# A transformer layer on one core: the weight-chunk cast moved within a group, one order for every step of the projection stage, and the residual rows made in one VectorE pass without the mean's term

### What does this kernel compute?

```python
x = x + LN(attention(LN(x), w_qkv, w_out, b_out))       # 16 heads of 16, rotary positions, softmax
x = x + LN(shared(x') + moe(x'))                        # x' = LN(x)
# shared(x') = (silu(x' sfc1^T) * (x' sfc2^T)) sfc3^T,  hidden width 512
# logits = x' gate_w^T (16 experts); top 2 of them, softmax over the two
# moe(x') = sum over the two experts of weight * silu(x' w1[e]^T) w2[e]^T, hidden width 128
```

### What does the change do?

In the attention, ScalarE casts the weight chunk in round 6 of a group instead of round 0, and GpSimd subtracts it as the last work of a group. In the second stage, odd and even steps get one order on every engine, the turned operand of odd batches (all but the last) gets a third buffer in a part of the weights' tile, the last expert weights are loaded after the gate of a late batch, and both scatters of a batch stand in one step. ScalarE's scaled projection (with the mean's term as bias, to O) and GpSimd's addition of O to X are replaced by one VectorE operation, X = projection * rstd + X. The mean's term, mean * rstd of each row, is kept in `shift`; the second norm takes it off with the row's own mean, and the last norms subtract `shift` from their bias.

```diff
             b = (G + 6) // NG
             if G % NG == 3 and b < B:
                 rotated(b, 2)
-            if chunk_at(G - 1) is not None:
-                c = chunk_at(G - 1)
-                pool.wait_ge(chunk_high, c + 1)
-                nc.gpsimd.tensor_tensor(chunk[:, :], chunk[:, :], chunk_hi[:, :].bitcast(F32), ALU.subtract).then_inc(chunk_low, 1)
             if 0 <= G + 1 < NGT:
                 max_split(G + 1)
...
+            if chunk_at(G - 1) is not None:
+                c = chunk_at(G - 1)
+                pool.wait_ge(chunk_high, c + 1)
+                nc.gpsimd.tensor_tensor(chunk[:, :], chunk[:, :], chunk_hi[:, :].bitcast(F32), ALU.subtract).then_inc(chunk_low, 1)
...
-            if r == 0 and chunk_at(G - 1) is not None:
+            if r == 6 and chunk_at(G - 1) is not None:
                 c = chunk_at(G - 1)
                 act.wait_ge(chunk_in, 16 * (c + 1 + c // (CHUNKS - 1)))
                 nc.scalar.copy(chunk_hi[:, :], chunk[:, :]).then_inc(chunk_high, 1)
...
+        spare = weights[:, (W2 + E * D - 2 * N) // P:(W2 + E * D) // P, :, :].rearrange("p a k r -> p (a k r)").rearrange("p (k c n) -> p k c n", k=2, c=DC)
+        t_hi.append(spare[:, 0, :, :])
+        t_lo.append(spare[:, 1, :, :])
...
-                xt, ot = [("xt", s - 1, c) for c in range(DC)], [("ot", s + 1, c) for c in range(DC)]
-                late = [("rank", s - 2, 0), ("gate", s - 1, 0)]
-                order += (xt + ot + late if s % 2 else xt + late + ot) + [("l", s - 1, 0)]
+                order += [("rank", s - 2, 0), *[("xt", s - 1, c) for c in range(DC)], ("gate", s - 1, 0), *[("ot", s + 1, c) for c in range(DC)], ("l", s - 1, 0)]
...
+            i = 0 if b % 2 == 0 else 2 if b < B - 1 else 1
...
             if kind == "ot":
                 if b > 0:
                     engine.wait_ge(proj_s, 2 * b)
-                if b % 2 and b > 1:
+            elif b == B - 1:
+                engine.wait_ge(proj_s, 2 * B)
+            else:
+                if b > 1:
                     engine.wait_ge(gate_s, b - 1)
-            elif b % 2:
-                engine.wait_ge(proj_s, 2 * min(b + 2, B))
-            elif b > 0:
-                engine.wait_ge(gate_s, b - 1)
-                engine.wait_ge(g_s, b // 2 * SC)
+                if b % 2 == 0 and b > 0:
+                    engine.wait_ge(g_s, b // 2 * SC)
...
+                if b == B - 1:
+                    sp.wait_ge(gate_s, B - 2)
...
                 nc.gpsimd.tensor_tensor(rstd[:, :], vareps[:, :], halves[:, :], ALU.pow).then_inc(pow_s, 1)
-
-            def add_rows(s):
-                pool.wait_ge(z1_s, (s + 1) * QT)
-                nc.gpsimd.tensor_tensor(tiles(X, s), tiles(X, s), tiles(O, s), ALU.add).then_inc(x1_s, 1)
...
             for s in range(LAST + 1):
-                scatter(s - 3, 1, 0)
                 if live(s):
                     first_scale(s)
-                scatter(s - 3, 1, 1)
-                if live(s):
-                    add_rows(s)
                 scatter(s - 2, 0, 0)
+                scatter(s - 2, 1, 0)
                 if live(s) or live(s - 1):
                     powers(s)
                 scatter(s - 2, 0, 1)
-            scatter(B - 1, 1, 0)
-            scatter(B - 1, 1, 1)
+                scatter(s - 2, 1, 1)
...
-            def scaled_projection(s):
-                act.wait_ge(nmr_s, 2 * s + 1)
-                for t in range(QT):
-                    nc.scalar.activation(O[:, s * QT + t, :], bank_y[t // 2][:, t % 2 * D:(t % 2 + 1) * D], ACT.Identity,
-                                         bias=nmr[0][:, t:t + 1], scale=rstd[:, t:t + 1]).then_inc(z1_s, 1)
-
...
+            high("ot", 1)
             for s in range(LAST + 1):
                 a, b = 2 * s - 2, 2 * s - 1
-                if s % 2 == 0:
-                    if early(a):
-                        silus(a)
-                        hidden(a)
-                    if live(s - 1):
-                        high("xt", s - 1)
-                    if live(s):
...
-                        second_norm(s)
-                else:
-                    if early(a - 1):
...
+                if live(s - 1):
+                    high("xt", s - 1)
+                if live(s - 1):
+                    logits_out(s - 1)
+                if s > 0 and live(s + 1):
+                    high("ot", s + 1)
+                if early(a):
+                    silus(a)
+                if a % SC == 0 and early(a - 1):
+                    keep(a // SC - 1)
+                if early(a):
+                    hidden(a)
+                if early(b):
+                    silus(b)
+                if live(s):
+                    second_norm(s)
+                if early(b):
+                    hidden(b)
...
+            def residual_rows(s):
+
+                dve.wait_ge(pow_s, s + 1)
+                for t in range(QT):
+                    nc.vector.scalar_tensor_tensor(X[:, s * QT + t, :], bank_y[t // 2][:, t % 2 * D:(t % 2 + 1) * D], rstd[:, t:t + 1],
+                                                   X[:, s * QT + t, :], ALU.mult, ALU.add).then_inc(z1_s, 1)
+                nc.vector.tensor_tensor(shift[:, s * QT:(s + 1) * QT], meanvar[0][:, :, 0], rstd[:, :], ALU.mult).then_inc(nmr_s, 1)
...
             def second_statistics(s):
-                dve.wait_ge(x1_s, s + 1)
+                dve.wait_ge(z1_s, (s + 1) * QT)
                 if s > 0:
                     dve.wait_ge(ratio_s, s)
                 statistics(s, 1, lambda t: X[:, s * QT + t, :], base[:, 0, :])
 
-            def scale_of_mean(s, i):
-                if i == 0:
-                    dve.wait_ge(pow_s, s + 1)
-                else:
-                    dve.wait_ge(ratio_s, s + 1)
+            def scale_of_mean(s):
+                dve.wait_ge(ratio_s, s + 1)
                 if s > 0:
-                    dve.wait_ge(x2_s if i else z1_s, s * QT)
-                nc.vector.scalar_tensor_tensor(nmr[i][:, :], meanvar[i][:, :, 0], -1.0, result[:, 0, :] if i else rstd[:, :],
+                    dve.wait_ge(x2_s, s * QT)
+                nc.vector.scalar_tensor_tensor(nmr[:, :], meanvar[1][:, :, 0], -1.0, result[:, 0, :],
                                                ALU.mult, ALU.mult).then_inc(nmr_s, 1)
...
+                slot_rows(s - 2)
                 if live(s):
                     first_statistics(s)
-                if s % 2 == 0:
...
-                        low("ot", s + 1)
-                    slot_rows(s - 2)
...
+                if live(s - 1):
+                    low("xt", s - 1)
+                if s == 0:
+                    low("ot", 1)
+                if live(s):
+                    residual_rows(s)
+                if s > 0 and live(s + 1):
+                    low("ot", s + 1)
+                if live(s - 1):
+                    best_two(s - 1)
+                if s == LAST:
+                    counts()
+                    ends()
+                if live(s):
+                    second_statistics(s)
+                if early(a):
                     multiply(a)
-                    if live(s - 1):
-                        best_two(s - 1)
-                    if s == LAST:
-                        ends()
                     hidden_low(a)
-                    if live(s):
-                        second_statistics(s)
-                    if live(s - 1):
-                        choices(s - 1)
-                    if s == LAST:
-                        owners()
+                if live(s - 1):
+                    choices(s - 1)
+                if s == LAST:
+                    owners()
+                if live(s):
+                    scale_of_mean(s)
+                if early(b):
                     multiply(b)
-                    if live(s):
-                        scale_of_mean(s, 1)
-                    if live(s - 1):
-                        two_weights(s - 1)
+                if live(s - 1):
+                    two_weights(s - 1)
+                    count(s - 1)
+                if early(b):
                     hidden_low(b)
-                    if live(s - 1):
-                        count(s - 1)
...
+                rank(s - 2)
...
+                turn("xt", s - 1)
                 if s == 1:
                     pe.wait_ge(shared_in, 16)
-                if s % 2 == 0:
+                if early(a - 1):
+                    second(a - 1)
+                gate(s - 1)
+                turn("ot", s + 1)
+                logits(s - 1)
+                if s > 0:
                     first(a)
-                    second(a - 1)
-                    turn("xt", s - 1)
-                    rank(s - 2)
-                    gate(s - 1)
-                    turn("ot", s + 1)
                     first(b)
-                    logits(s - 1)
-                else:
-                    second(a - 1)
-                    turn("xt", s - 1)
-                    turn("ot", s + 1)
-                    rank(s - 2)
-                    gate(s - 1)
```

(132 more changed lines are left out.)

6 lines of the change are left out of this document (removed).

### Where does the old version spend its time?

One profiled execution on the slowest core, in us unless ns is written; L12 is line 12 of the kernel. 1 busy time (PEld: TensorE's weight loads), 2 busy tenths in 40 slices (PEclk: granted clock), 3 DMA queues, 4 the chain that ended last, 5 costly groups with the idle time before them and its releaser, 6 DMA issues. The chain is left out here.

```text
span 1105.2 us, 15583 instructions
## 1 busy us (share of the span) xinstructions
PE 847.0 (77%) x4978; PEld 530.0 (48%) x4978; DVE 615.8 (56%) x1166; ACT 560.0 (51%) x1121; POOL 400.6 (36%) x466
## 2 busy tenths in 40 slices
PE   4477976877868859859858984879878868888852
PEld 3343433333323324324423323768767668887742
DVE  4476765565646646646547722557464545553355
ACT  2126755556546547546646772544443246665243
POOL 4240602502503403413400001255565517666354
PEclk9579997898998889889989997989887989999976
DMA  7858455354364355355356005133234645556967
GB/s 128 204 139 185 63 117 128 78 116 115 80 125 117 93 106 116 87 105 127 95 106 126 2 1 193 44 110 106 98 133 138 175 115 175 174 171 201 241 98 114
DMA packets 112159, 133.84 MB, mean 121 GB/s; under 512 B 16716, under 2 KB 80206, under 8 KB 112080
## 3 DMA queue, kind: packets, MB, share of 16 engines
q1 hardware_dynamic: 96192, 107.08, 40.6%
q0 software_dynamic: 15888, 25.77, 9.9%
HBM read 68.18 MB, written 60.39 MB: 116 GB/s over the span
## 5 line engine op out<-in xcount | busy, mean ns | idle before, releaser
L452 DVE TENSOR_REDUCE negmax<-ring 128x2 f32<-128x1024 f32 x256 | 310.8, 1221 | 142.0 <-PE ring L599 139.5
L403 ACT ACTIVATE probs<-score 128x512 f32<-128x512 f32 x512 | 278.9, 600 | 93.0 <-PE score L611 92.9
L611 PE MATMUL score<-q_st,k_st 64*128 64x512 f32 x512 | 222.9, 496 | 107.0 <-ACT probs L403 98.8
L611 PEld LDWEIGHTS score<-q_st,k_st 64*128 64x128 f32 x512 | 90.3, 198 | 261.0 <-ACT probs L403 200.3
L599 PE MATMUL ring<-k_st,q_st 48*128 48x512 f32 x512 | 193.2, 485 | 8.7 <-DMA k_st<-rows_in 4.6
L623 PE MATMUL av<-probs,v_aug 128*32 128x512 f32 x1024 | 150.3, 661 | 2.5 <-ACT probs L403 1.2
L331 POOL TENSOR_TENSOR chunk<-chunk,chunk_hi 128x512 f32<-128x512 f32 x24 | 30.5, 1272 | 303.0 <-ACT chunk_hi L412 303.0
L1458 POOL DMA_INDIRECT rows_out<-m_y,m_rows x80 | 78.5, 981 | 62.0 <-ACT m_y L1524 44.0
L599 PEld LDWEIGHTS ring<-k_st,q_st 48*128 48x128 f32 x512 | 74.7, 203 | 14.0 <-issue 7.3
L412 ACT CAST chunk_hi<-chunk 128x512 fp32r<-128x512 f32 x24 | 14.9, 619 | 102.2 <-DMA chunk<-in_experts_t 87.8
L1598 DVE TENSOR_TENSOR m_h_lo<-m_bank_t,m_h_hi 128x512 fp32r<-128x512 f32 x40 | 27.7, 691 | 56.4 <-ACT m_h_hi L1510 56.2
(11 more groups left out here) (209 smaller groups left out, 1817.1 us busy)
## 6 DMA issues: line engine op xcount, KB each, us to landing
q_st<-rows_in SPq DMA_DIRECT2D x96, 128.0 KB, 4.5
k_st<-rows_in SPq DMA_DIRECT2D x96, 128.0 KB, 5.5
m_rows<-records SPq DMA_DIRECT2D x80, 129.0 KB, 2.4
weights<-split SPq DMA_DIRECT2D x8, 1024.0 KB, 5.7
split<-chunk_hi SPq DMA_DIRECT2D x24, 256.0 KB, 4.0
split<-chunk SPq DMA_DIRECT2D x24, 256.0 KB, 4.5
chunk<-in_experts_t SPq DMA_DIRECT2D x22, 256.0 KB, 2.8
O<-rows_out POOLq DMA_DIRECT2D x10, 512.0 KB, 10.1
```

Source lines behind the costliest of these rows:

```text
L403: nc.scalar.activation(probs[r // 2 % 2][r % 2][:, a, :], score[:, a, :], ACT.Exp, scale=HD ** -0.5).then_inc(exp_done, 1)
L452: nc.vector.tensor_reduce(negmax[Gn % 2][:, t, 2 * p:2 * p + 2], ring[t % 2][:, :, :], AX.X, ALU.max, negate=True).then_inc(max_done, 1)
L611: nc.tensor.matmul(score[:, a, :], k[rows, kt * P:(kt + 1) * P], q[rows, :], start=True, stop=True).then_inc(sc_ps, 1)
```

### How long did it take before?

| | |
|---|---|
| time, median of 3 runs | 1106.54 us (1099.69 to 1107.25) |
| the profiled execution | 1106.99 us, span 1105.2 us |
| TensorE busy | 847.0 us (77% of the span) |
| VectorE busy | 615.8 us (56%) |
| ScalarE busy | 560.0 us (51%) |
| GpSimd busy | 400.6 us (36%) |
| mean granted TensorE clock | 0.878 of full speed |
| a score matmul (TensorE, line 611), mean | 496 ns |
| first and last chunk cast (ScalarE, line 412) | 128.6 us and 588.6 us from the span's start |

### What was predicted before the run?

The prediction saw ScalarE and TensorE feeding each other in the attention, chunk stops nearly fully on the path. From 1106.5 us it took 87 (attention) and 9 (projection stage): 1010 us, range 988 to 1045.

### What happened to the run time?

The edit saved 11.0% of the run time.

| | before | after |
|---|---|---|
| time, median of 10 runs each | 1101.29 us | 981.37 us |
| ratio, with its 95% interval | | 0.8898 (0.8868 to 0.8928) |
| span of the profiled execution | 1105.2 us | 977.5 us |
| attention: first to last score matmul | 589.5 us | 497.4 us |
| projection stage: last score matmul to first load of expert rows | 226.7 us | 188.8 us |

The change makes the kernel 120 us faster; of the 127.7 us between the two profiled spans, 92 lie in the attention, 38 in the projection stage, and 2.6 are given back behind them. The three stretches in the windows view, first of before, then of after. The columns are the stretch, its length, the busy time of TensorE, of its weight loads, of VectorE, ScalarE and GpSimd with counts, the granted clock as a share of full speed, the DMA share and GB/s.

The account below looks back on a forecast made before the run.

Parts of the forecast that it names:

- the second term of the sum: Projection stage: shorter chain from projection to routing, 22 us over 8 batches at most, 40% of it taken: 9 us less.
- The attention, forecast at 87 us less: Attention loop: 85% of ScalarE's 102.2 us of waits for weight chunks comes back, small waits stay: minus 87 us.
- The pass, in the sum at 22 us at most: Projection stage: four VectorE passes of 0.42 us replace ScalarE and GpSimd work, 2.8 us less a batch, 22 us at most.
- The last norms, forecast under 1 us more: Last norms: one tiny VectorE operation each, under 1 us together.
- The other side: SyncE places maxima and heads late, cancelling the chunk gain, and the stage's order costs: 1122 us; over 1% slower: chance 0.03.
- Its second half: Projection stage: the new order costs some 2 us a batch, part of the 1122 us case.

### Why was the prediction wrong?

The prediction was 1010 us with a range from 988 to 1045; measured were 981.4 us. The direction and the main cause were right. What failed is the second term of the sum, the projection stage: it was put at 9 us and measured 38, since it priced the removed operations and gave the new order of the queues no gain.

**The main cause.** The kernel is 120 us faster, and 92 us of it come from the attention, where ScalarE no longer stands in its queue for a weight chunk that is still being loaded: 13.3 us of waits instead of 102.1. With this part of the change alone (the cast in round 6, GpSimd's subtraction as the last work of a group) the kernel took 1017.2 us, a ratio of 0.920. With the subtraction moved in the same way and the cast left in round 0 it took 1117.5 us. The two differ in nothing else, so the place of the cast is the cause.

**The attention, forecast at 87 us less: right, though two terms were missing that nearly cancel.** The prediction took 85% of 102.2 us for what the waits of the chunks would give back, and expected small waits to stay. The account by TensorE: it waits 90.1 us less for ScalarE's exponentials (98.8 to 8.7), 16.1 us more for row maxima, and is busy 16.8 us less with the same matmuls at a higher clock (0.96 granted instead of 0.89), together 90.8 of the 92.1 us measured. The prediction left room for a new wait and gave the clock nothing; that 87 came so near is in part luck.

**The projection stage, forecast at 9 us less: this step failed, it was 38 us.** The prediction summed what the one VectorE pass takes out of the norm chain (2.8 us a batch) and took 40% of that for the whole stage. The stage wasn't bound by that chain alone. TensorE stood there for low parts of its operands, which came late because ScalarE, which makes the high parts first, was held by a copy. This copy, of the shared network's sums, had to wait for a scatter or for those sums and stood at the head of odd steps. The prediction spoke of the new order only as a possible cost, and didn't read ScalarE's order against its waits. With the attention's part and nothing but that copy moved, the kernel took 992.9 us and the stage 203.1 us instead of 222.8: 19.7 us from one call moved, which makes two copies in each of four steps. In the changed kernel, with only the copy put back to the head of the step, the stage took 204.0 us instead of 188.8 and the kernel 996.2 us instead of 981.4. The 38 us are then 20 from the new orders, as much as that copy's move gives alone, 14 from the pass on top of them, and 4 by which the stage was shorter already with the attention's part alone.

**The clock had no term.** The prediction showed a matmul that took 0.79 us behind a stop and gave the effect no time. In the projection stage TensorE's busy time fell from 175.7 to 160.4 us for the same 1004 matmuls. One gap of 4.14 us was followed by some 9 us at a granted clock of 0.50, the 1.2 GHz level, in which 8 transposes took 1.97 us; the 8 ahead of the gap had taken 1.03 us at the full 2.4 GHz. The Trainium skill, "TensorE: Matmul & The Clock Gate", section "What's actually happening", has the same two levels, an idle one at 1.2 and a busy one at 2.4 GHz; by that page the trace agrees. So a stop on TensorE costs more than its length: of the 19.7 us that the copy's place gave, 11.1 were busy time.

**The pass, in the sum at 22 us at most: it gives 14 us or costs, by the order.** It removes ScalarE and GpSimd work of 2.3 and 2.2 us a batch and puts four operations of 477 ns on VectorE. In the new orders it gives 13.6 us of the stage (with all orders and no pass it took 202.4 us, with it 188.8) and some 10 us of the kernel (991.0 to 981.4). In the old orders it costs 9.4 us of the stage (222.8 to 232.2) and 5.2 us of the kernel; with the copy already out of the way it costs 16.5 us of the stage (203.1 to 219.6) and some 15 of the kernel (992.9 to 1007.7). TensorE's waits for low parts ahead of one matmul of the routing (`rank`) grew from 8.9 to 14.7 us there. The trace shows the longest of them where the pass stands ahead of those low parts in VectorE's queue, in the old even steps: the low parts began 3.5 us after the start of their transposes instead of 1.8. The new order makes these low parts ahead of the pass, and that matmul no longer stands behind their transposes. The other new orders (third buffer, turned rows, scatters, even steps) give nothing without the pass, 203.1 against 202.4 us, but 31 us once the pass is in. Which of them the pass needs wasn't tried: no run changed only the pass's place in VectorE's queue, so that this place is the whole reason is argued and not shown.

**The last norms, forecast under 1 us more:** the last stretch is 2.6 us longer (215.3 to 217.9). That is no more than it varies: five kernels without the operation took 215.3 to 220.0 us for this stretch, four with it 217.9 to 219.5. No run was made of that operation alone. The attention too differed between kernels that have the same one, from 490.5 to 500.3 us, so single stages are sure to some 5 us only.

**The other side** that the prediction named, row maxima placed late because SyncE is held, did come, but with 16 us and not with the full wait. Its second half, a new order that costs some 2 us a batch, did not: from one batch's projection to the next, the last five steps took 18.3 us each instead of 18.6 to 25.7. One step got longer, from 19.3 to 20.6 us.

### What carries over to other kernels?

Before costing the operations that a change removes, read each engine's queue for an instruction that waits on something slow (a load, a scatter) ahead of work that others need at once, and move it back to where its input is surely there; here that gave 89 us in the attention and 20 us in the next stage, with no work removed. An operation fused onto another engine is worth what its new place in that engine's queue leaves of it: the same pass gave 14 us of the stage in one order and cost 9 to 17 in another. When TensorE's waits go away, add what its clock gives back.

### What did the runs show of the hardware?

A gap of TensorE of about 4 us was paid a second time: the granted clock was 1.00 from 760 to 778 us, 0.50 from 782 to 791 us behind the gap and 0.97 after that, and over whole stages the same matmuls took 175.7 us of busy time at a mean granted clock of 0.87 and 160.4 us at 0.96. ScalarE's copy with an unmet wait held two independent casts behind it: they started at 781.00 us, right behind the start of the copy at 780.52, though the transposes that they read had started at 777.20 and taken 1.03 us. The Trainium skill, "TensorE: Matmul & The Clock Gate", in the table of specifications that opens the page, calls the queues of ScalarE, VectorE and GpSimd strict FIFO; by that the trace agrees. A VectorE pass that scales 256 PSUM columns by a value per row and adds SBUF rows took 477 ns, against 424 ns for statistics over the same columns.
